# Layer 1 attention: the sum over keys by GpSimd adds and one f32 matmul per query block

**Profile.** One profiled execution on the slowest core, in us unless ns is written; L12 is line 12 of the kernel. 1 busy time (PEld: TensorE's weight loads), 2 busy tenths in 40 slices (PEclk: granted clock), 3 DMA queues, 4 the chain that ended last, 5 costly groups with the idle time before them and its releaser, 6 DMA issues.

```text
span 1619.4 us, 22397 instructions; the slowest of 8 cores (1603.4 to 1619.4 us)
## 1 busy us (share of the span) xinstructions
PE 1494.7 (92%) x7382; PEld 651.8 (40%) x7382; DVE 690.6 (43%) x1201; ACT 656.8 (41%) x919; POOL 161.2 (10%) x241
## 2 busy tenths in 40 slices
PE   0999999999999999999999897468999999999998
PEld 0544444444443344444444343123454444444443
DVE  1634555546334355554552123556123001455545
ACT  0532454554444445545544452334320333533330
POOL 2001011010110100101101000336000000000000
PEclk9999999999999999999999998889999999999999
DMA  9423455555465655555554518535300000122222
GB/s 163 140 79 65 102 121 109 118 111 114 99 140 122 128 111 114 113 110 110 119 104 89 145 40 185 185 134 147 63 1 1 1 1 11 43 72 66 69 75 85
DMA packets 86899, 154.12 MB, mean 95 GB/s; under 512 B 18611, under 2 KB 24891, under 8 KB 85380
## 3 DMA queue, kind: packets, MB, share of 16 engines
q0 software_dynamic: 28496, 54.54, 22.0%
q1 hardware_dynamic: 58292, 98.15, 19.7%
HBM read 183.85 MB, written 23.33 MB: 128 GB/s over the span
## 4 chain that ended last, share of the span: by engine, by line
PE 77%; DMA 11%; DVE 4%; issue 3%; ACT 2%; SPq 2%; POOL 1%; DVEq 0%; ACTq 0%; POOLq 0%
PE PS L673 19%; PE PS L683 9%; PE PS L906 7%; PE PS L870 6%; PE PS L727 6%; PE PS L635 5%; PE PS L710 4%; PE PS L844 4%; PE PS L614 4%; PE PS L815 3%; PE PS L854 3%; PE PS L880 3%; DMA sums<-YS 3%; DMA recs<-rc 2%; DMA sc<-sums 2%
## 5 line engine op out<-in xcount | busy, mean ns | idle before, releaser
L1242 ACT ACTIVATE ET<-PS,negB 128x1024 bf16<-128x1024 f32 (+1 forms) x320 | 312.1, 1027 | 272.0 <-PE PS L710 272.0
L673 PE MATMUL PS<-XN,WR 128*128 128x512 bf16 x1536 | 360.4, 379 | 7.5 <-DVE H L988 2.8
L673 PEld LDWEIGHTS PS<-XN,WR 128*128 128x128 bf16 x1536 | 142.4, 98 | 194.0 <-issue 40.2
L683 PE MATMUL PS<-H,WR 128*128 128x512 bf16 x768 | 182.0, 381 | 1.3 <-DVE mx L969 0.8
L727 PE MATMUL PS<-ET,VX 128*65 128x512 bf16 (+3 forms) x640 | 144.3, 348 | 7.6 <-DVE ET L1019 7.5
L1231 ACT ACTIVATE TH<-PS 128x512 f32<-128x512 f32 x128 | 76.4, 598 | 162.4 <-PE PS L673 103.6
L635 PE MATMUL PS<-XN,WR 128*128 128x512 bf16 x512 | 119.2, 379 | 3.6 <-DVE nm L961 2.8
L984 DVE SCALAR_TENSOR_TENSOR PB<-TH,PS 128x512 bf16<-128x512 f32 x96 | 65.9, 687 | 120.9 <-ACT TH L1231 120.9
L870 PE MATMUL PS<-Q,K 128*128 128x512 bf16 x512 | 114.7, 379 | 1.6 <-ACT ET L1343 1.6
L906 PE MATMUL PS<-ET,VO 128*128 128x512 bf16 x512 | 114.6, 379 | 0.0
L683 PEld LDWEIGHTS PS<-H,WR 128*128 128x128 bf16 x768 | 71.0, 98 | 97.4 <-issue 21.7
(11 more groups left out here) (121 smaller groups left out, 1482.6 us busy)
## 6 DMA issues: line engine op xcount, KB each, us to landing
WLAND<-WselT SPq DMA_DIRECT2D x128, 256.0 KB, 3.7
WR<-wgb POOLq DMA_DIRECT2D x48, 256.0 KB, 4.0
WR<-wub POOLq DMA_DIRECT2D x48, 256.0 KB, 3.9
WR<-wdb POOLq DMA_DIRECT2D x48, 256.0 KB, 5.1
XL<-x SPq DMA_DIRECT2D x16, 512.0 KB, 3.8
RB<-recs SPq DMA_DIRECT2D x64, 128.0 KB, 3.6
X<-x1park SPq DMA_DIRECT2D x32, 256.0 KB, 3.5
outT<-X SPq DMA_DIRECT2D x32, 256.0 KB, 3.0
```

The costliest lines, as they stand in the source:

```text
L673: mm = t.matmul(FB(n), W[:, k, :], XN[:, k, ds(hf * 1024 + b * 512, 512)], start=(k == 0), stop=(k == EC - 1))
L683: mm = t.matmul(FB(n), W[:, k, :], H[:, hc, ts(b, 512)], start=(hc == 0), stop=(hc == HCH - 1))
L1242: s.activation(ET[:, g % 2, a, :, c0:512], PS3[:, 2 * a:2 * a + 2, c0:512], AF.Exp, bias=negB[:, 2 * hp + a:2 * hp + a + 1], scale=0.125). ...
```

**Timings so far.**

| | us |
|---|---|
| time, median | 1618.1 |
| profiled execution, its own time | 1620.89 |
| profiled execution, span of the slowest core | 1619.4 |
| PE busy in the span | 1494.7 (92%) |
| VectorE busy | 690.6 (43%) |
| ScalarE busy | 656.8 (41%) |
| GpSimd busy | 161.2 (10%) |

**Reference program.**

```
q = x @ Wq + bq;  k = x @ Wk + bk;  v = x @ Wv + bv        # x: 2048 x 1024 per core
dist_sq = sum(q*q)[:, None] + sum(k*k)[None, :] - 2 * q @ k.T
attn = softmax(exp(-dist_sq), axis=-1)
s = (attn @ v) @ Wo + bo
x = x + s * silu(x_normalised @ Wmix.T + bmix)
```

**Change tried.** GpSimd adds the sixteen tiles of a query block in f32, in a chain of fifteen adds into SACC (two buffers), each started as its tile is written. The sixteen matmuls against bf16 ones become one matmul of SACC against a matrix of f32 ones. It stands behind the block's first chunk instead of ahead of it, and waits for the fifteenth add. GpSimd fills the f32 ones once.

```diff
+    SACC = ar.place("SACC", [128, 2, 512], F32, 177 * KB)
+    ones32 = ar.place("ones32", [128, 128], F32, 64 * KB)
...
 def run_gpsimd(e):
...
+        e.wait_ge(q1_mm, 32)
+        e.memset(ones32[:, :], 1.0).then_inc(one32, 1)
+        for n in range(4):
+            if n >= 2:
+                e.wait_ge(sum1_mm, n - 1)
+            for kt in range(1, TTILES):
+                a = 15 * n + kt - 1
+                e.wait_ge(e2, TTILES * n + kt + 1)
+                if kt > 1:
+                    e.wait_ge(sacc, a)
+                e.tensor_tensor(SACC[:, n % 2, :],
+                                SACC[:, n % 2, :] if kt > 1 else ET1[:, n % 2, 0, :],
+                                ET1[:, n % 2, kt, :], ALU.add).then_inc(sacc, 1)
...
 def run_tensor(t):
...
                 if oc == 0:
                     t.wait_ge(e2, TTILES * (n + 1))
-                    t.wait_ge(*((rec1, n - 1) if n >= 2 else (nksq_ev, 1) if n == 0
-                                else (bmix_cp, 1)))
-                    for kt in range(TTILES):
-                        mm = t.matmul(BK(6 + n % 2), ones[:, :], ET1[:, n % 2, kt, :],
-                                      start=(kt == 0), stop=(kt == TTILES - 1))
-                    mm.then_inc(sum1_mm, 1)
                 p = n * EC + oc
                 t.wait_ge(*((qsq_ev, 4) if p < 2 else (f_nrm, p - 1)))
                 for kt in range(TTILES):
                     mm = t.matmul(BK(4 + p % 2), VO[:, kt, ts(oc, 128)], ET1[:, n % 2, kt, :],
                                   start=(kt == 0), stop=(kt == TTILES - 1))
                 mm.then_inc(pv1_mm, 1)
+                if oc == 0:
+                    t.wait_ge(sacc, 15 * (n + 1))
+                    if n == 0:
+                        t.wait_ge(one32, 1)
+                        t.wait_ge(nksq_ev, 1)
+                    if n >= 2:
+                        t.wait_ge(rec1, n - 1)
+                    t.matmul(BK(6 + n % 2), ones32[:, :], SACC[:, n % 2, :], start=True,
+                             stop=True).then_inc(sum1_mm, 1)
```

More of the change, by code:

```diff
@@ L334, in build @@
                                             sem("y_n"))
-    wmx = sem("wmx")
+    wmx, sacc, one32 = sem("wmx"), sem("sacc"), sem("one32")
     l_sp, l_xp = sem("l_sp"), sem("l_xp")
```

**Estimate beforehand.** TensorE was taken to bound the stage: 13.8 us removed less 4.4 to 6 us added gives 8 to 9.5 us, less about 1 us bank wait and 1 us for VectorE; likeliest gain 7 us, 1611 us, range 1606 to 1618 us.

**After the run.** Change in run time: -0.53%.

The changed kernel takes 1610.33 us (median) against 1618.34 us for the kernel before; the ratio is 0.9947, with a 95% interval of 0.9936 to 0.9958, a gain of 6.8 to 10.4 us. Medians are over all executions, some of which, of either kernel, ran slower with the granted clock of one die down to 0.81; ratios and intervals compare the others alone, and are what counts. The profiled execution took 1610.33 us, its slowest core 1608.8 us.

A forecast was written before the change was run, and what follows sets the result against it.

The forecast's parts named there:

- TensorE bounds the stage, so what leaves its queue leaves the end: From first score tile to last chunk TensorE is always busy; queue time removed shortens the end unless something new makes it wait.
- Removed: 13.8 us: Four groups of sixteen matmuls leave TensorE's queue, 3.45 us each from start to start, 13.8 us in all.
- Added: 1.1 to 1.5 us for each f32 matmul, 4.4 to 6 us: Four f32 matmuls join TensorE's queue, priced from an earlier one of 512 columns (1.12 us) plus issue time.
- In the last block the third chunk waits about 1 us for its bank, since the reciprocal starts later: Last block: reciprocal and multiplication take about 4.1 us against one chunk of 3.45 us; score tiles hide this in earlier blocks.
- GpSimd keeps up in the first block, with an add of 1.45 us: First block: a score tile comes every 1.73 us, and the first chunk leaves 3.45 us for the last add.
- 1 us lost because VectorE slows beside GpSimd: VectorE products beside GpSimd take 1.20 us against 0.69 us; VectorE has slack, so 1 us is allowed.
- The strongest way to the other side: adds too slow for the first block: Adds take 2.9 us, fifteen need 43.5 us against 26 us of tiles; TensorE waits some 14 us, time about 1624 us.

**Why the prediction was right.**

The main cause: the stage is bound by TensorE's queue, and the change takes more of it out than it puts in. Four groups of sixteen bf16 matmuls (13.8 us) became four f32 matmuls (3.4 us), and one new wait of 1.1 us came in, which makes a gain of 9.3 us; the stage from the first score tile to the end, taken from the traces, went from 241.35 to 232.08 us, 9.27 us shorter. The whole kernel went from 1618.34 to 1610.33 us, ratio 0.9947 (0.9936 to 0.9958); 1611 us with 1606 to 1618 us had been forecast, within 2%. Point by point:

- *TensorE bounds the stage, so what leaves its queue leaves the end.* Right. With only the sum's place changed and the sixteen bf16 matmuls kept, the stage did not shrink but grew by 1.10 us to 242.45 us; so the gain comes from the exchange of sixteen matmuls for one, not from the place.
- *Removed: 13.8 us.* Right: the stage's 9.27 us come out of this term with the two below.
- *Added: 1.1 to 1.5 us for each f32 matmul, 4.4 to 6 us.* This is the term that was mis-sized. TensorE was held 0.86 us for each, 3.4 us in all, so that 10.4 us went and not 8 to 9.5. The price was taken from the row of an earlier f32 matmul (1.12 us), which stood behind a pause of 0.42 us in issue, and issue time was put on top; in a full queue the price is the time from the start of the sum to the start of what follows. The Trainium skill, FP8 and Floating Point Precision, "TensorE Precision Notes", has true FP32 in four passes through the array; the trace agrees: 0.86 us against 0.216 us for one bf16 matmul of the same 512 columns (3.45 us over sixteen).
- *In the last block the third chunk waits about 1 us for its bank, since the reciprocal starts later.* Right: 1.1 us, and it appeared alone, at the same size, when only the place was changed. The two lengths that were set against each other, 3.36 + 0.69 = 4.05 us and 3.45 us, give 0.6 us; the rest is 0.27 us before the reciprocal starts, 0.10 us between it and the multiplication, and 0.14 us until TensorE goes on.
- *GpSimd keeps up in the first block, with an add of 1.45 us.* Right with room: an add took 1.17 us on average, a pair of them 2.45 us against 3.45 us in which two tiles come, and the last add was done 1.9 us before TensorE came.
- *1 us lost because VectorE slows beside GpSimd.* The slowing was there (0.693 to 0.905 us for the product of two SBUF tiles), the loss was not. With all adds taken out VectorE was back at 0.692 us, and the stage stayed at 232.08 us.
- *The strongest way to the other side: adds too slow for the first block.* It did not happen, but the mechanism is real: with a second add per tile the stage took 241.29 us, 9.21 us longer, and the kernel 1617.34 us, ratio to the kernel before 1.0001 (0.9991 to 1.0011). A pace of 2.11 us for a tile, against 1.73 us between tiles, made TensorE wait 4.83 us at the first sum and run on at a granted clock of 0.50 for a while; with a shorter wait at the last sum that was enough to lose the gain.

The f32 matmuls (priced 1.0 to 2.6 us too high in all) and the allowance for VectorE (1 us) cover the difference between the 7 us of the forecast and the 9.27 us of the stage. The whole kernel's gain, 6.8 to 10.4 us by the interval, holds both figures; that its median came within 0.7 us of 1611 us is partly luck, since the stage itself gained 2.3 us more than forecast.

Putting the sum behind the first chunk is a trade that was seen to pay: with the f32 matmul ahead of it the stage took 234.83 us, 2.75 us more, as TensorE waited 1.73 us in the first block and 1.66 us in the last for the final adds, and not in the two between.

**What to carry to other kernels.**

A reduction over partitions by a matmul with ones costs TensorE one pass per tile; where TensorE bounds the stage and another engine idles, adding the tiles first leaves one matmul, and the gain can be summed from the start-to-start times of the matmuls that go and come. The other engine needs only to hold the pace at which tiles appear in the tightest block, and work put between the last tile and the sum hides its last adds; where it was a fifth too slow there (2.11 us a tile against 1.73 us), TensorE's waits, and the lower clock behind the first of them, gave the gain back. Look also for who read the old result early: the reciprocal that now starts later cost 1.1 us in the one block that has nothing to interleave.

**What the runs showed of the hardware.**

VectorE instructions with two SBUF inputs grew beside the adds of GpSimd (0.693 to 0.905 us on average), those with one input in PSUM did not (0.688 us both times). A VectorE sum that started 0.05 us after a GpSimd add took 1.65 us and not 0.69. The Trainium skill, SBUF — State Buffer, "SBUF: two separate sides", says that VectorE instructions with two SBUF inputs and GpSimd instructions that read SBUF share a port pair that one holds for its whole instruction while the other is blocked; the trace agrees, with 0.96 us more for the VectorE sum against 1.15 us for an add.

GpSimd's add of 512 elements per partition into f32 took 1.15 us where its inputs were two bf16 tiles and 1.17 us on average where they were an f32 and a bf16 tile. The Trainium skill, GPSIMD Engine Reference, "Elementwise — side-by-side cycle accounting", measured 4497 ns for 2048 f32 elements; a quarter, 1.12 us, is an estimate from that page, and the trace agrees within 0.05 us. In a chain where each add needs the one before, two took 2.45 us; an add of the chain and one outside it, in turn, took 2.11 us together. That is not the chain alone: the one outside added a bf16 tile to itself, and its row is 1.03 us.

After TensorE had waited 4.83 us it ran the sum and the first of the next score tiles at a granted clock of 0.50 (1.2 GHz) and lost another 1.0 and 1.5 us by it; after the waits of 1.73 and 1.66 us the chunks that followed ran at their usual 3.45 us.
